# Two graph layers on 32 graphs: low parts of the last probabilities on VectorE, the last output projections in two parts, the last scales in halves

### Which function is being tuned?

```python
def layer1(h, adj):                       # h: 32 x 512 x 512
    q, k, v = (split_heads(h @ W.T + b) for W, b in ((Wq, bq), (Wk, bk), (Wv, bv)))
    scores = einsum("bhqd,bhkd->bhqk", q, k) / 8
    attn = softmax(where(adj == 0, -inf, scores), axis=-1)
    out = einsum("bhqk,bhkd->bhqd", attn, v)
    return merge_heads(out) @ Wo.T + bo
x = layernorm(x + layer1(x, adj))         # x comes from layer 0
```

### Which lines change?

It changes nothing before the last graph. In the last graph the low parts of half pairs 8 to 15 (pairs 4 to 7) are written by VectorE (`vlo`), those of 0 to 7 by GpSimd as before, and the orders of all five queues are rewritten. In the ending the output projection of each tile has two parts: `P0` to `P3` multiply the first three of four chunks, three of them queued before the last two `weigh`, each into a score bank of its own; `O0` to `O3` add the last chunk. `O0` and `O1` wait for one half of the last chunk, `O2` and `O3` for the other. The scales are computed for tiles 0 and 1 (`yrs`) and for tiles 2 and 3 (`yrs1`).

```diff
 LAST_TENSOR_PLAN = (
     "k1 weigh weigh scores scores O0 O1 O2",
-    "weigh scores scores weigh O3 q2 k2 weigh",
-    "weigh scores scores W0 W1 scores W2 scores",
-    "weigh weigh W3 q3 k3 weigh weigh scores",
-    "scores scores scores weigh weigh weigh weigh weigh",
+    "O3 weigh weigh scores scores q2 k2 weigh",
+    "weigh scores scores W0 W1 scores W2 W3",
+    "weigh weigh scores q3 k3 weigh weigh scores",
+    "scores weigh weigh scores scores weigh weigh weigh",
     "weigh",
 )
...
 LAST_VECTOR_PLAN = (
...
-    "vt vt sum evQ3 inv vt reduce reduce",
-    "reduce vt reduce vt vt sum reduce inv",
-    "vt vt reduce reduce reduce vt inv sum",
-    "vt vt sum inv sum",
+    "vt reduce reduce vt evQ3 vt sum reduce",
+    "reduce reduce vlo vlo vt inv reduce vt",
+    "vt vt reduce reduce reduce vt sum vlo",
+    "vlo vt reduce vt vt inv vlo vlo",
+    "sum sum inv vlo vlo",
 )
...
 LAST_GPSIMD_PLAN = (
     "norm turn lo lo lo lo norm yrs",
-    "turn lo lo norm turn lo lo norm",
-    "turn lo lo norm turn lo lo norm",
-    "turn norm lo turn lo lo lo norm",
+    "turn lo lo norm turn norm lo lo",
+    "turn norm turn norm turn norm turn norm",
     "turn",
 )
...
 TENSOR_ENDING = (
-    "weigh weigh O0 O1 O2 O3",
+    "P0 P1 P2 weigh weigh P3 O0 O1",
+    "O2 O3",
 )
 VECTOR_ENDING = (
-    "sum evO0 evO1 yst0 yst1 evO2 yst2 evO3",
-    "yst3 yrs",
+    "sum evO0 evO1 yst0 yst1 evO2 evO3 yrs",
+    "yst2 yst3 yrs1",
 )
 GPSIMD_ENDING = (
-    "norm turn yrs",
+    "norm turn yrs yrs1",
 )
...
+                if kind == "P":
+                    if i == 0:
+                        pe.wait_ge(s_red, R.n(32, 0))
+                        pe.wait_ge(o_lo, R.n(8, -2))
+                    for c in range(C - 1):
+                        for s, m in PARTS:
+                            pe.matmul(S_bank[i][:, :], oT[:, s, c, i * P:(i + 1) * P], wo[:, m, c, :],
+                                      start=(c, s, m) == (0,) + PARTS[0], stop=False)
+                if kind == "O" and R is end:
+                    pe.wait_ge(o_lo, R.n(8, i // 2 - 1))
+                    for s, m in PARTS:
+                        last = pe.matmul(S_bank[i][:, :], oT[:, s, C - 1, i * P:(i + 1) * P], wo[:, m, C - 1, :],
+                                         start=False, stop=(s, m) == PARTS[-1])
+                    last.then_inc(ring_mm, 1)
...
-                    act.wait_ge(ln_pool[1], R.n(2, 0))
+                    act.wait_ge(ln_pool[1], R.n(2, i // 2 * 2 if R is end else 0))
...
+            def probs_lo(R, m):
+                if m == LAST_LO:
+                    dve.wait_ge(p_lo, R.n(16, m))
+                ph, a = m // 2, m % 2
+                dve.wait_ge(p_hi, R.n(16, m + 1))
+                split_lo(turned_lo_prob[:, ph % 2, 2 * a:2 * a + 2, :, :],
+                         turned_lo_prob[:, ph % 2, 2 * a:2 * a + 2, :, :].bitcast(F32),
+                         turned_hi_prob[:, 2 * a:2 * a + 2, :, :], p_lo)
```

More of the change, by code:

```diff
@@ L122 @@
 LAST_SCALAR_PLAN = (
[L123 to L131, removed]
+    "evQ1 lows exp exp turn hi exp exp",
+    "hi exp exp hi hi lows exp exp",
+    "exp evQ2 turn exp hi exp exp evW0",
+    "hi lows evW1 exp turn exp evW2 evW3",
+    "fin0 lows hi hi exp exp exp exp",
+    "evQ3 turn lows hi hi exp exp turn",
+    "exp exp fin1 fin2 lows exp exp hi",
+    "hi exp turn exp lows hi hi turn",
+    "lows hi hi turn fin3",
 )
 LAST_VECTOR_PLAN = (
[L134 to L137, removed]
[4 rows of a table removed]
-    "reduce vt reduce vt vt sum reduce inv",
-    "vt vt reduce reduce reduce vt inv sum",
-    "vt vt sum inv sum",
[3 rows of a table added]
+    "vt reduce reduce sum reduce yst3 vt yrs",
[4 rows of a table added]
+    "reduce reduce vlo vlo vt inv reduce vt",
+    "vt vt reduce reduce reduce vt sum vlo",
+    "vlo vt reduce vt vt inv vlo vlo",
+    "sum sum inv vlo vlo",
 )
@@ L201 @@
 )
-UNITS = {"scores": (16, 4), "reduce": (32, 6), "inv": (8, 1), "exp": (32, 6), "norm": (8, -1), "vt": (32, 4), "mv": (8, 0), "hi": (16, 0), "lo": (16, 0), "weigh": (16, -2), "lows": (8, -1), "sum": (8, -1), "turn": (8, -1), "sv": (8, 1), "rs": (8, 1), "rl": (8, 0)}
+UNITS = {"scores": (16, 4), "reduce": (32, 6), "inv": (8, 1), "exp": (32, 6), "norm": (8, -1), "vt": (32, 4), "mv": (8, 0), "hi": (16, 0), "lo": (16, 0), "vlo": (16, 8), "weigh": (16, -2), "lows": (8, -1), "sum": (8, -1), "turn": (8, -1), "sv": (8, 1), "rs": (8, 1), "rl": (8, 0)}
 TENSOR_ENDING = (
-    "weigh weigh O0 O1 O2 O3",
+    "P0 P1 P2 weigh weigh P3 O0 O1",
+    "O2 O3",
 )
@@ L220 @@
 NEXT_ONLY = set("NCDEV") | {"pre", "red", "aexp", "evD", "lst", "lrs", "lap", "bo", "evV"}
-LAST_ONLY = {"O", "evO", "yst", "yrs", "fin"}
+LAST_ONLY = {"O", "P", "evO", "yst", "yrs", "fin"}
+LAST_LO = 8
 def parse(name):
@@ L460, in alpha_of, with out_bank @@
             return prob[:, i % SLOTS, :] if R is prologue else alpha[:, :]
+        def out_bank(R, i):
+            return S_bank[i] if R is end else R_bank[R.bank(f"O{i}")]
         def all_rounds(eng, run, last_plan):
@@ L696, in piece @@
                     project(S_bank[2][:, :], lambda s, c: oT[:, s, c, 0:P], lambda m, c: wo[:, m, c, :], bias_mm)
-                if kind == "O":
+                if kind == "P":
[12 more added lines that the diff above has]
+                    last.then_inc(ring_mm, 1)
+                elif kind == "O":
                     out_b = ring(R, name)
@@ L915, in layer_stats, with layer_scales @@
                 dve.bn_aggr(meanvar[which][:, i, :], stats[which][:, i % 2, :]).then_inc(ln_dve[which], 1)
-            def layer_scales(which, count):
-                dve.wait_ge(ln_dve[which], count(2 * T))
-                dve.tensor_scalar(var_eps[which][:, :], meanvar[which][:, :, 1], EPS, None,
+            def layer_scales(which, stats_done, t0=0, t1=T):
+                dve.wait_ge(ln_dve[which], stats_done)
+                dve.tensor_scalar(var_eps[which][:, t0:t1], meanvar[which][:, t0:t1, 1], EPS, None,
                                   ALU.add).then_inc(ln_dve[which], 1)
-                dve.tensor_scalar(neg_mean[which][:, :], meanvar[which][:, :, 0], -1.0, None,
+                dve.tensor_scalar(neg_mean[which][:, t0:t1], meanvar[which][:, t0:t1, 0], -1.0, None,
                                   ALU.mult).then_inc(ln_dve[which], 1)
@@ L970, in piece @@
                 if kind == "lrs":
-                    layer_scales(0, lambda c: R.nx(10, c))
+                    layer_scales(0, R.nx(10, 2 * T))
                 if kind == "E":
@@ L1000, in piece @@
                     dve.wait_ge(ring_mm, R.ring(out_name, 1))
-                    dve.tensor_tensor(t_ap, R_bank[R.bank(out_name)][:, :], t_ap, ALU.add).then_inc(ring_done, 1)
+                    dve.tensor_tensor(t_ap, out_bank(R, i)[:, :], t_ap, ALU.add).then_inc(ring_done, 1)
                 if kind == "yst":
                     dve.wait_ge(ring_done, R.ring(f"O{i}", 1))
-                    layer_stats(1, lambda c: R.n(10, c - 10), i, tokens[R.buffer(-1)][:, i, :])
-                if kind == "yrs":
-                    layer_scales(1, lambda c: R.n(10, c - 10))
+                    before = 2 if R is end and i >= 2 else 0
+                    layer_stats(1, lambda c: R.n(10, c - 10 + before), i, tokens[R.buffer(-1)][:, i, :])
+                if kind == "yrs" and R is end:
+                    layer_scales(1, R.n(10, 6 * i - 6), 2 * i, 2 * i + 2)
+                elif kind == "yrs":
+                    layer_scales(1, R.n(10, -2))
             def reduce_scores(R, s):
@@ L1053, in run_round @@
                             invert_sums(R, i)
+                        elif kind == "vlo":
+                            probs_lo(R, i)
                         elif kind == "sum":
@@ L1094, in probs_lo, with scales @@
                                    ALU.subtract).then_inc(p_lo, 1)
-            def scales(which, full, half):
+            def scales(which, full, half, t0=0, t1=T):
                 pool.wait_ge(ln_dve[which], full)
-                pool.tensor_tensor(rstd[which][:, :], var_eps[which][:, :], minus_half[:, :],
+                pool.tensor_tensor(rstd[which][:, t0:t1], var_eps[which][:, t0:t1], minus_half[:, t0:t1],
                                    ALU.pow).then_inc(ln_pool[which], 1)
                 pool.wait_ge(ln_pool[which], half)
-                pool.tensor_tensor(shift[which][:, :], neg_mean[which][:, :], rstd[which][:, :],
+                pool.tensor_tensor(shift[which][:, t0:t1], neg_mean[which][:, t0:t1], rstd[which][:, t0:t1],
                                    ALU.mult).then_inc(ln_pool[which], 1)
@@ L1117, in piece @@
                     scales(0, R.nx(10, 10), R.nx(2, 1))
-                if kind == "yrs":
+                if kind == "yrs" and R is end:
+                    scales(1, R.n(10, 6 * i - 4), R.n(2, 2 * i - 1), 2 * i, 2 * i + 2)
+                elif kind == "yrs":
                     scales(1, R.n(10, 0), R.n(2, -1))
```

### What does the profiler show before the change?

One profiled execution on the slowest core, in us unless ns is written; L12 is line 12 of the kernel. 1 busy time (PEld: TensorE's weight loads), 2 busy tenths in 40 slices (PEclk: granted clock), 3 DMA queues, 4 the chain that ended last, 5 costly groups with the idle time before them and its releaser, 6 DMA issues.

```text
span 3111.8 us, 58284 instructions
## 1 busy us (share of the span) xinstructions
PE 2959.5 (95%) x19084; PEld 2499.3 (80%) x19084; DVE 2748.2 (88%) x6556; ACT 2426.8 (78%) x5031; POOL 2070.7 (67%) x1415
## 2 busy tenths in 40 slices
PE   5999999999999999999999999999999999999995
PEld 4788888888888888888888888888888888888874
DVE  5898998988999998998989999889999989989884
ACT  4877888777887777887777877778887778877774
POOL 2567676667776667766667766677766667766664
PEclk8999999999999999999999999999999999999997
DMA  3666666666666666766666766566766666665654
GB/s 129 210 213 232 227 240 217 219 216 233 226 239 222 208 227 225 243 230 216 213 224 221 248 223 221 211 228 232 244 222 217 220 224 223 244 225 211 221 208 159
DMA packets 306413, 685.39 MB, mean 220 GB/s; under 512 B 56896, under 2 KB 90432, under 8 KB 273344
## 3 DMA queue, kind: packets, MB, share of 16 engines
q1 hardware_dynamic: 306112, 681.68, 63.2%
HBM read 375.40 MB, written 306.18 MB: 219 GB/s over the span
## 4 chain that ended last, share of the span: by engine, by line
PE 57%; DVE 20%; DMA 8%; issue 6%; ACT 4%; POOL 4%; SPq 1%; ACTq 0%; POOLq 0%; DVEq 0%
PE R_bank L646 32%; PE O_bank L735 10%; PE S_bank L716 8%; DVE blocked L1033 4%; PE L_bank L646 4%; DMA turned_lo_prob<-scratch 3%; DVE alpha L958 3%; PE L_bank L637 3%; DVE qk_pair L930 3%; DVE prob L1013 2%; DMA scratch<-blocked 2%; DVE scale_cols L919 2%; POOL o_half L1087 2%; DVE o_half L1041 2%; DVE stats L913 1%
## 5 line engine op out<-in xcount | busy, mean ns | idle before, releaser
L1093 POOL TENSOR_TENSOR turned_lo_prob<-turned_lo_prob,turned_hi_prob 128x1024 fp32r<-128x1024 f32 x512 | 1251.9, 2462 | 551.8 <-ACT turned_hi_prob L764 549.4
L852 ACT ACTIVATE prob<-prob,small_cols 128x512 f32<-128x512 f32 x1024 | 729.4, 714 | 172.6 <-DVE r_cols L1022 157.2
L1033 DVE STREAM_TRANSPOSE blocked<-prob 128x512 f32<-128x512 f32 x1024 | 696.5, 694 | 61.1 <-ACT prob L852 39.7
L1013 DVE CUSTOM_DVE_ANT_0 prob<-S_bank,mask 128x512 f32<-128x512 f32 x1024 | 675.5, 683 | 15.0 <-PE S_bank L716 10.1
L764 ACT ACTIVATE turned_hi_prob<-turned_lo_prob 128x1024 fp32r<-128x1024 f32 x512 | 534.9, 1052 | 50.5 <-DMA turned_lo_prob<-scratch 40.1
L735 PE MATMUL O_bank<-turned_hi_prob,v_st 128*128 128x256 f32 x2048 | 519.5, 291 | 44.1 <-DVE o_half L1041 23.3
L735 PE MATMUL O_bank<-turned_lo_prob,v_st 128*128 128x256 f32 x2048 | 505.5, 284 | 0.0
L735 PEld LDWEIGHTS O_bank<-turned_hi_prob,v_st 128*128 128x128 f32 x2048 | 393.0, 192 | 92.1 <-POOL turned_lo_prob L1093 66.3
L716 PE MATMUL S_bank<-qk_pair 64*128 64x512 f32 x3072 | 435.5, 411 | 12.9 <-DVE qk_pair L930 8.7
L646 PE MATMUL R_bank<-wv,x1T 128*128 128x256 f32 x3072 | 419.4, 287 | 15.6 <-DVE v_st L909 15.6
L646 PEld LDWEIGHTS R_bank<-wv,x1T 128*128 128x128 f32 x3072 | 383.1, 189 | 34.7 <-DVE v_st L909 22.5
(11 more groups left out here) (90 smaller groups left out, 4494.5 us busy)
## 6 DMA issues: line engine op xcount, KB each, us to landing
scratch<-blocked SPq DMA_DIRECT2D x256, 1024.0 KB, 4.4
turned_lo_prob<-scratch SPq DMA_DIRECT2D x256, 1024.0 KB, 5.6
tokens<-xT SPq DMA_DIRECT2D x128, 256.0 KB, 5.8
tokens<-x SPq DMA_DIRECT2D x128, 256.0 KB, 3.1
r_wide<-r_scratch SPq DMA_DIRECT2D x512, 64.0 KB, 3.2
out<-tokens SPq DMA_DIRECT2D x128, 256.0 KB, 4.3
r_scratch<-r_cols SPq DMA_DIRECT2D x256, 16.0 KB
tokens<-adj SPq DMA_DIRECT2D x1, 1024.0 KB, 6.4
```

Source lines behind the costliest of these rows:

```text
L852: act.activation(prob_tile(R, s), prob_tile(R, s), ACT.Exp, bias=negmax[:, slot:slot + 1], scale=-1.0, accum_out=psum_row[:, ph % 2, j:j + ...
L1013: dve.tensor_tensor_reduce(prob_tile(R, s), score_bank(R, s)[:, :], mask[:, s % 8 // 2, :], -SCALE, HUGE, ALU.add, ALU.min, negmax[:, slot ...
L1033: dve.transpose(blocked[:, ph % 2, :, :, 2 * (s % 2) + s % 4 // 2, :].rearrange("p d c i -> p c d i"), prob_tile(R, s).rearrange("p (d c i ...
L1093: pool.tensor_tensor(lo_ap, lo_ap.bitcast(F32), turned_hi_prob[:, 2 * a:2 * a + 2, :, :].bitcast(F32), ALU.subtract).then_inc(p_lo, 1)
```

### How long did it take before?

| what | value |
|---|---|
| median of three runs | 3111.64 us |
| profiled execution, its time | 3113.64 us |
| profiled execution, its span | 3111.8 us |
| PE busy, share of the span | 2959.5 us, 95% |
| DVE busy | 2748.2 us, 88% |
| ACT busy | 2426.8 us, 78% |
| POOL busy | 2070.7 us, 67% |
| 3065 to 3085: PE busy, granted clock | 7.51 of 20 us, 0.50 and 0.67 |
| sums of pairs 4, 5, 6 and 7 end | 3059.00, 3068.97, 3080.43, 3090.07 us |
| last low part of `oT` ends | 3093.58 us |
| last projection ends | 3103.01 us |
| last scales start and end on POOL | 3105.09, 3106.37 us |

### What happened to the run time?

Run time stayed within half a per cent, down by 0.31%.

The changed kernel takes 3104.26 us (median of 8 runs, 3099.96 to 3107.18), the kernel before, in the same comparison, 3115.06 us (8 runs, 3110.63 to 3119.3). The ratio is 0.9969 with a 95% interval of 0.9960 to 0.9978: faster by 9.7 us of 3115, between 6.9 and 12.5 us. The profiled execution of the changed kernel was the slowest of the eight (3107.18 us) and has a span of 3105.4 us.

A forecast was written before the change was run, and what follows sets the result against it. No engine is full; loops of waits bound the last graph, and 39 matmuls precede the end. Gains of 2 + 3 + 1 + 8.6, nearly 15 us, less 1 us for the new order, gave 3098 us, range 3093 to 3104.

The forecast's parts named there:

- new orders: Last graph: the new order of scores, sums and turns can lose some of the gain; 1 us taken off.
- pair 4: Last graph: two low halves done some 2 us earlier on VectorE than on GpSimd; gain about 2 us.
- pairs 5 and 6: Last graph: the loop over the DMA takes over, 18 us where the trace before has 21.4; 3 us more gained.
- pair 7: Last pair: 27 matmuls queued ahead of its sums fill its wait; gain 1 us, part from a higher clock.
- from the last sums to the end: Ending: from the last low part of oT to the end 9.6 us, 18.2 before; 8.6 us gained.
- the count of 9.6 us: Ending after the last low part: O2 and O3 1.4 us, VectorE about 3, GpSimd 1.2, two applies 1.5, plus store.
- the loop over the two transfers: Last graph: sums end, VectorE turns the last block (0.71 us), store (4.29 us) and load (5.64 us) for the pair after next.

### Why the prediction had the direction right and the size wrong

The prediction said 3098 us, in a range of 3093 to 3104 us, from a gain of nearly 15 us less 1 us for the new orders. The measured time is 3104.26 us, just outside the range, and the gain by the ratio 9.7 us. The direction was right, the gain too large by 4 us. The kernel before also had a higher median in the comparison, 3115.06 us against the 3111.64 us that the forecast started from; from 3111.64 us the measured ratio would give 3102.0 us. So it is the gain, and not the 0.3 us outside the range, that has to be explained.

In the two traces, counted from the first matmul of the last round, the gain is 9.0 us. A pair is the four softmax tiles whose sums TensorE makes together, and its time runs from the end of one pair's sums to the end of the next. Term by term, forecast and found:

| term | forecast, us | found, us |
|---|---|---|
| pair 4 | 2 | 1.2 |
| pairs 5 and 6 | 3 | 1.4 |
| pair 7 | 1 | 1.0 |
| from the last sums to the end | 8.6 | 7.5 |
| new orders; found: up to the sums of pair 3 | -1 | -2.1 |

**The main cause of the gain is the ending.** With the new ending alone, and all else as before, the kernel was 7.2 us faster (ratio 0.9977). In all six executions with the new ending the time from the last sums to the end of the span was 14.2 us; in the two with the old ending it was 21.7 us. A block of 39 matmuls, 9.38 us, no longer stands between the last part of the attention output and the end. In its place three matmuls per tile are left, and two of the four last normalisations are done ahead of the last scales. The split of the projections and the scales in halves were not run apart; an estimate from the traces for the second is 1.4 us (1.52 us of normalisation behind the last scales in place of 2.93).

**The end was forecast at 8.6 us and gave 7.5 us.** The step that failed is the count of 9.6 us from the last low part of the attention output to the end; it was 10.7 us. It counted the additions and statistics of tiles 2 and 3 alone behind that low part, as if those of tiles 0 and 1 were over by then. TensorE still did the nine matmuls of the fourth first part after the last sums (2.09 us), ahead of the three that tile 0 lacked, and VectorE's first addition began at 3094.05 us, where the low part ended at 3094.68 us. From there to 3100.3 us VectorE worked through four additions and four statistics almost without a pause: it, and no longer TensorE, sets the pace there. Whether it helps to put the fourth first part behind the last parts of tiles 0 and 1 was not run.

**The 1 us for the last pair was right, by the clock alone.** The prediction gave it to faster low parts and in part to a higher clock. The 27 matmuls of the first projection parts took 6.7 us, more than the wait of 5.9 us that was there before, and the low halves of pair 7 had ended 1.9 us before them (3087.33 and 3089.25 us). So the faster subtraction bought nothing in this pair. The last sums took 1.9 us in place of 3.8, at a granted clock of 0.96 from 3082.5 to 3093.0 us; the sums of pair 6, after idle time, took 3.75 us, at 0.60 from 3075.0 to 3082.5 us. With the ending alone the last pair was 1.3 us shorter. The Trainium skill ("TensorE: Matmul & The Clock Gate", section "Part 1: The HAM clock gate") says that the clock is throttled by default and that activity releases it. The trace agrees.

**The low parts were forecast at 2 us for pair 4 and 3 us for pairs 5 and 6; they gave 1.2 and 1.4 us.** With low parts and orders changed and the old ending kept, the kernel was 3.4 us faster, with an interval from 0.3 to 6.2 us, and in its trace pairs 4 to 7 took 39.0 us in place of 43.0; the difference between the changed kernel and the ending alone is 2.5 us, with intervals that overlap. Three steps of the prediction were off:

- For pair 4 it priced the subtraction and took it for the only thing that the sums wait for. The kernel before, timeline by engine, pairs 4, 5 and 6:

```profile
3049.66 4.72 POOL L1093 TENSOR_TENSOR turned_lo_prob<-turned_lo_prob,turned_hi_prob 128x1024 fp32r<-128x1024 f32 x2 [2.85 <-ACT turned_hi_prob L764]
...
3054.26 0.83 DVE L1041 TENSOR_TENSOR o_half<-O_bank,o_half 64x256 f32<-64x256 f32 x2
...
3055.23 0.55 PE L735 MATMUL O_bank<-turned_hi_prob,v_st 128*128 128x256 f32 x1 [0.81 <-DVE o_half L1041]
...
3065.20 0.55 PE L735 MATMUL O_bank<-turned_hi_prob,v_st 128*128 128x256 f32 x1 [6.21 <-DVE o_half L1041]
...
3076.66 0.58 PE L735 MATMUL O_bank<-turned_hi_prob,v_st 128*128 128x256 f32 x1 [7.71 <-POOL turned_lo_prob L1093]
```

  The low halves of pair 4 ended at 3054.38 us, but the addition of pair 3's sums at 3055.09 us, and the matmuls began at 3055.23; for pair 5 it was 3064.83, 3065.05 and 3065.20 us. Two waits ended within a microsecond, and in these two pairs a faster subtraction alone buys next to nothing. In pairs 6 and 7 the low halves did end last, but the second high half of pair 6 was itself there only at 3074.12 us, which leaves some 1.1 us to gain, an estimate from GpSimd's 2.34 us behind it and VectorE's 1.23. With the subtractions put on VectorE in the old orders, together with the new ending, pairs 4 to 7 took 45.1 us, 3.5 us more than with the ending alone, most of it in pair 5, and the kernel was only 5.0 us faster than before.
- It took the loop over the two transfers as 18 us for pairs 5 and 6: 11 us from the end of the sums of pair 4 to the high part of pair 6, then 3.4 and 3.8 us. With the low parts of pair 5 moved ahead, so that the transfers alone held this stretch, the loop took 19.6 us: 11.5 us for the first part (the load took 6.1 us and not 5.64), then 4.4 us, because the addition of the previous sums stood between the low halves and the matmuls, and 3.75 us. In the changed kernel it was 20.1 us, before 21.4.
- It left 1 us for the queues. In the changed kernel the high part of pair 4 started 3.3 us after the sums of pair 3, since its load was queued behind the transfers of the softmax sums; with the load put first it was 1.2 us. Pair 5 took 11.05 us, since exponentials and reduces stood ahead of its halves; with the halves put first it took 8.20 us, and pair 6 gave 2.4 us of that back to the transfers.

**What the new orders do.** Under the new ending the four combinations are, in us against the kernel before: old orders with the low parts on GpSimd -7.2, old orders on VectorE -5.0, new orders on GpSimd -1.2, new on VectorE -9.7. Each of the two alone came out slower, at the places in the queues that were tried; together they gain 2.5 us by the ratios. What the times show firmly is the 8.5 us between VectorE and GpSimd within the new orders (the intervals do not touch). At least 1.2 us of it is GpSimd's order: in pair 5 its low halves stood behind a multiplication that waited for a transfer. The loss of the new orders on GpSimd is nearly as firm (ratios 0.9977 and 0.9996, with intervals that overlap by 0.0001). The loss of VectorE within the old orders and the 2.5 us are not beyond the spread of the times. They rest on single traces of pairs 4 to 7: 45.1 us for VectorE in the old orders, 41.6 for the ending alone, 39.4 for the changed kernel. Over the whole round the trace of the changed kernel was no shorter than that of the ending alone (109.0 and 108.6 us), as it lost 2.7 us before pair 4.

**Still open.** From the first matmul of the last round to the end of the sums of pair 3 the changed kernel took 55.4 us against 53.3. The prediction had nothing for this stretch but the 1 us for the new orders. At a granted clock of 0.66 over the 10 us around them, where it was 1.00 before, the sums ahead of pair 0 took 1.6 us more and the scores behind them 1.1 us more, which is more than the whole difference. The clock fell in three of the five executions with the new orders (pair 0 ended 24.4 to 25.7 us into the round) and in none of the three with the old ones (21.9 to 22.0 us); where it stayed full with the new orders, pair 0 ended at 21.7 and 22.5 us. TensorE's order up to the sums ahead of pair 0 is the same in all of them. Whether the new orders of the other engines make the fall likelier, or it was chance, eight executions cannot tell. Where it fell it cost 2 to 3 us of this round.

### What carries over to other kernels?

In a tail where one engine does a block of work after the last input is there, split that work along the sum: do what needs only the early chunks in a wait that the trace shows, and leave the last chunk. Together with the scales in halves it was worth 7.2 us here, with no matmul fewer.

Before pricing a faster step, list everything that the consumer waits for with the time at which each ended. If two end within a microsecond, the faster step buys no more than that microsecond until the other is moved too; and once it is, look for the loop that comes next, here the store and load of 11.5 us.

A change of engine and a change of order belong together in kernels with in-order queues. Test them crossed: one alone can look like a loss, as both did here.

### What did the runs show of the hardware that was not expected?

VectorE and GpSimd both took longer where they overlapped on instructions with two inputs in SBUF. GpSimd's instructions after 3067 us in the changed kernel (start us, us, engine, line, operation), where VectorE did its low halves from 3067.03 to 3069.93 us:

```profile
3067.91 0.93 POOL L1121 TENSOR_TENSOR o_half<-o_half,r_wide 128x256 f32<-128x256 f32 x1 [8.26 <-DMA r_wide<-r_scratch]
3069.37 1.14 POOL L1141 TENSOR_TENSOR oT<-o_half,oT 128x256 fp32r<-128x256 f32 x1 [0.53 <-ACT oT L784]
```

The median of either line is 0.74 us. VectorE's second half, which overlaps them, took 1.76 us by the chain of waits, where the median of these eight is 1.23 us; the two halves together 2.89 us and not 2.36. In the kernel with the old orders and both changes GpSimd's multiplication took 1.71 us beside a VectorE half. The Trainium skill ("SBUF — State Buffer", section "SBUF: two separate sides") says that a VectorE instruction with two SBUF inputs and a GpSimd instruction that reads SBUF need one shared port pair, an exclusive lock for the whole instruction, so that the later one waits. The traces fit this. VectorE's second half follows its first while GpSimd's first instruction runs until 3068.84 us, and 1.23 us after that is 3070.07, near its end at 3069.93. In the other kernel the VectorE half ran from 3069.82 to 3071.05 us and the multiplication began at 3069.93; 0.74 us after the half is 3071.79, near its end at 3071.64. No run changed this overlap by itself.

The idle time of TensorE before the sums ahead of pair 0 did not decide whether its clock fell. It stayed full after 3.02 us of idle time in the kernel with the ending alone, and fell after 2.62 us in the changed kernel (3.77 us for the same sums, where they took 2.18).
